# Zero padding for the routed attention written by GpSimd in the second lookup stage, buffers with other places, and one dummy exponential

## The edit

The five memsets of GpSimd leave their place after `xn_ready[4]`. Three go into three rounds of the second lookup, and that of `v2` behind the last tile of the single-head attention (`o1_ps`). So that the places are free then, the exponentials of the single-head attention and the sum of `both_cases` use ring slots 4 and 5, `w_qT` lies in `chosen`, and `q_even` and what follows it lie further back. ScalarE does one exponential on one number after `summed_T(3, 0)`.

```diff
-        w_qT = big[:, 0:D]
+        w_qT = chosen[:, 0:D]
...
-        o += 8 * CH
+        o = max(o + 8 * CH, 2 * SP + NT * D + 4 * SP)
...
 (second_lookup, at the end of round t)
                     if NT <= t - 2:
                         normalise_weights(t - 2)
+                    if t == NT + 3:
+                        nc.gpsimd.memset(mpad[:], 0.0)
+                    if t == NT + 4:
+                        pool.wait_ge(wnorm_ready, t - 1)
+                        link(nc.gpsimd.memset(q_even[head_rows[1], :, :].bitcast(FP32), 0.0))
+                    if t == NT + 5:
+                        nc.gpsimd.memset(q_odd[head_rows[0], :, :].bitcast(FP32), 0.0).then_inc(pads_zero, 1)
...
             nc.gpsimd.memset(w_thrice[:, :, :, 3, :], 0.0).then_inc(thrice_zero, 1)
+            pool.wait_ge(o1_ps, NT)
+            link(nc.gpsimd.memset(v2, 0.0))
             for k in range(2):
                 pool.wait_ge(rs_part, k + 1)
                 nc.gpsimd.partition_all_reduce(...)
-            pool.wait_ge(xn_ready[4], 1)
-            nc.gpsimd.memset(v2, 0.0)
-            link(nc.gpsimd.memset(mpad[:], 0.0))
-            link(nc.gpsimd.memset(q_even[head_rows[1], :, :].bitcast(FP32), 0.0))
-            nc.gpsimd.memset(q_odd[head_rows[0], :, :].bitcast(FP32), 0.0).then_inc(pads_zero, 1)
-            pool.wait_ge(pads_zero, 1)
             nc.gpsimd.memset(v2[:, :, :, K1:K1 + 1], 1.0).then_inc(pads_zero, 1)
...
 (look_and_attend; the transposes on TensorE read the same slots)
-                        nc.scalar.activation(mring[:, s % 2, 0:SEQ], ps[0:T, 0:SEQ], ACT.Exp,
+                        nc.scalar.activation(rings[:, 4 + s % 2, 0:SEQ], ps[0:T, 0:SEQ], ACT.Exp,
...
             summed_T(3, 0)
+            nc.scalar.activation(small[0:1, 62:63], ones1[:, 0:1], ACT.Exp)
             routed_setup()
...
 (both_cases)
-                whole = rings[:]...[:, 0:NT * D]...
+                whole = rings[:]...[:, 4 * SP:4 * SP + NT * D]...
```

More of the change, by code:

```diff
@@ L1224, in both_cases @@
                 dve.wait_ge(p1T_ps, NT)
-                whole = rings[:].rearrange("p r s -> p (r s)")[:, 0:NT * D].rearrange("p (t d) -> p t d", t=NT)
+                whole = rings[:].rearrange("p r s -> p (r s)")[:, 4 * SP:4 * SP + NT * D].rearrange("p (t d) -> p t d", t=NT)
                 link(nc.vector.tensor_tensor(whole, h[:], y[:], ALU.add))
@@ L1703, in look_and_attend @@
                             at = (3 + kt // 3) * BANK + (kt % 3) * T
-                            last = nc.tensor.transpose(ps[0:T, at:at + T], mring[:, u % 2, T * kt:T * (kt + 1)],
+                            last = nc.tensor.transpose(ps[0:T, at:at + T], rings[:, 4 + u % 2, T * kt:T * (kt + 1)],
                                                        ident[0:T, 0:T])
```

## The computation

```python
h = h + _L0_attn_ref(_layernorm(h), ...)          # 8 heads, softmax
h = h + _L0_ffn_ref(_layernorm(h), ...)           # product keys: top 16 of 64, twice, then top 16 of the sums
h = h + _L1_attn_ref(_layernorm(h), kernel)       # one head; the row with the least row sum is left out
h = h + _L1_ffn_ref(_layernorm(h), ...)           # routed attention

def _L1_ffn_ref(x, r_w1, r_b1, r_w2, r_b2, ...):
    logits = jax.nn.relu(x.mean(axis=1) @ r_w1 + r_b1) @ r_w2 + r_b2
    sel = jnp.argmax(jax.nn.softmax(logits, axis=-1), axis=-1)
    params = [(wq0, wk0, wv0, wo0), (wq1, wk1, wv1, wo1), (wq2, wk2, wv2, wo2)]
    for i, nkv in enumerate((8, 4, 1)):
        yi = gqa(x, *params[i], nkv)              # 8 query heads of 16, nkv key heads
        out = jnp.where((sel == i)[:, None, None], yi, out)
    return out
```

## Where the time went without the edit

| what | value |
|---|---|
| time, median of 3 | 1172.94 us (1170.08 to 1175.52) |
| time of the profiled execution | 1176.97 us |
| its span, slowest core (core 5) | 1175.1 us |
| span of the other cores | 1165.1 to 1168.2 us |
| busy PE, DVE, ACT, POOL | 81%, 80%, 57%, 12% |
| chain that ended last | PE 44%, DVE 40%, ACT 5%, issue 5%, POOL 2% |
| second lookup stage | about 772 to 906 us |
| GpSimd memset of `q_odd` (L684) | starts 950.14 us, 3.51 us |
| ScalarE table load before the routing's exponential (L858) | starts 943.96 us, 1.28 us |
| last step of the routing chain (L1293) | starts 954.25 us, 0.14 us |

### One profiled run, no edit

One profiled execution on the slowest core, in us unless ns is written; L12 is line 12 of the kernel. 1 busy time (PEld: TensorE's weight loads), 2 busy tenths in 40 slices (PEclk: granted clock), 3 DMA queues, 4 the chain that ended last, 5 costly groups with the idle time before them and its releaser, 6 DMA issues.

```text
span 1175.1 us, 17219 instructions; the slowest of 8 cores (1165.1 to 1175.1 us)
## 1 busy us (share of the span) xinstructions
PE 947.6 (81%) x5532; PEld 740.9 (63%) x5532; DVE 938.1 (80%) x3602; ACT 672.4 (57%) x987; POOL 139.4 (12%) x259
## 2 busy tenths in 40 slices
PE   2689999999999989989889977556654348889996
PEld 2578999999889877666667755323433324555554
DVE  1389999889787968889789988789999578877751
ACT  1288888888788868767667764132222031444443
POOL 0000000000000001032222213023533040000000
PEclk9899999999999999989889999676876568888887
DMA  4222012220222112022020200100000000000000
GB/s 109 67 54 55 15 41 55 54 49 7 55 54 55 24 32 54 10 47 55 1 54 1 55 1 4 21 4 2 0 1 1 1 0 1 1 1 1 1 7 12
DMA packets 27127, 31.21 MB, mean 27 GB/s; under 512 B 15555, under 2 KB 20766, under 8 KB 27038
## 3 DMA queue, kind: packets, MB, share of 16 engines
q1 hardware_dynamic: 25734, 29.01, 11.4%
q10 hardware_dynamic: 1304, 1.11, 0.3%
HBM read 4.36 MB, written 0.52 MB: 4 GB/s over the span
## 4 chain that ended last, share of the span: by engine, by line
PE 44%; DVE 40%; ACT 5%; issue 5%; POOL 2%; SPq 2%; DMA 1%; DVEq 0%; ACTq 0%
PE ps L1438 35%; PE ps L1644 6%; DVE stage L1165 4%; DVE rings L1079 4%; DVE top L1146 3%; DVE best L1163 3%; DVE rings L1076 3%; DVE sims L1143 2%; DVE stage L1366 2%; DVE sims L1122 2%; DVE pt_rest L1093 2%; POOL stage L619 2%; ACT pt_high L692 1%; DVE top L1118 1%; ACT rings L692 1%
## 5 line engine op out<-in xcount | busy, mean ns | idle before, releaser
L1079 DVE CUSTOM_DVE_ANT_0 rings<-rings 114x1025 f32<-114x1025 f32 x144 | 177.4, 1232 | 5.0
L692 ACT ACTIVATE rings<-ps 114x1026 f32<-114x1026 f32 (+1 forms) x146 | 150.1, 1028 | 45.2 <-PE ps L1477 23.6
L790 ACT ACTIVATE rings<-rings,rowmax 114x1025 f32<-114x1025 f32 x144 | 165.1, 1146 | 10.8 <-DVE rowmax L1079 10.7
L1644 PE MATMUL ps<-ident,rings 114*114 114x114 f32 x1296 | 151.8, 263 | 10.6 <-DVE pt_rest L1093 5.5
L1644 PEld LDWEIGHTS ps<-ident,rings 114*114 114x114 f32 x1296 | 135.8, 135 | 33.7 <-issue 25.6
L1438 PE MATMUL ps<-pt_whole,v_whole 114*128 114x342 f32 x432 | 140.7, 463 | 0.0
L887 ACT ACTIVATE big<-ps 114x684 f32<-114x684 f32 (+1 forms) x108 | 75.5, 739 | 102.4 <-PE ps L1438 101.4
L1366 DVE TENSOR_REDUCE stage<-ps 114x1 f32<-114x342 f32 (+1 forms) x216 | 99.1, 507 | 35.6 <-PE ps L1438 35.5
L1076 DVE TENSOR_SCALAR rings<-rings 114x1025 f32<-114x1025 f32 x144 | 101.9, 707 | 30.9 <-ACT rings L692 29.9
L619 POOL TENSOR_TENSOR stage<-top 114x16 f32<-114x16 f32 (+5 forms) x144 | 41.0, 322 | 651.4 <-DVE top L1126 569.4
L1438 PE MATMUL ps<-k_both,q_high 128*114 128x342 f32 x432 | 112.3, 369 | 5.8 <-DMA q_rest<-kq_rest 5.8
(11 more groups left out here) (260 smaller groups left out, 1735.2 us busy)
## 6 DMA issues: line engine op xcount, KB each, us to landing
q_high<-kq_high SPq DMA_DIRECT2D x32, 256.5 KB, 4.8
q_rest<-kq_rest SPq DMA_DIRECT2D x32, 256.5 KB, 4.9
k_both<-kq_high SPq DMA_DIRECT2D x16, 256.5 KB, 3.0
k_both<-kq_rest SPq DMA_DIRECT2D x16, 256.5 KB, 3.9
base<-in_position_table SPq DMA_DIRECT2D x1, 513.0 KB
w_vo<-in_L_attn_Wv ACTq DMA_DIRECT2D x1, 512.0 KB
w_o<-in_L_attn_Wo ACTq DMA_DIRECT2D x1, 512.0 KB
routes<-in_L_ffn_W_q SPq DMA_DIRECT2D x2, 256.0 KB
```

What stands on the lines that cost most here:

```text
L692: return nc.scalar.activation(dst, src, ACT.Copy)
L790: nc.scalar.activation(mring[:, u % 3, 0:SEQ], mring[:, u % 3, 0:SEQ], ACT.Exp, bias=rowmax[:, u % UNITS:u % UNITS + 1], scale=-1.0, accum ...
L1079: nc.vector.tensor_tensor_reduce(out=mring[:, s % 3, 0:SEQ], in0=ring[:, s % 3, 0:SEQ], in1=mring[:, s % 3, 0:SEQ], scale=-1.0 / math.sqrt ...
L1644: last = nc.tensor.transpose(ps[0:T, at:at + T], mring[:, u % 3, T * kt:T * (kt + 1)], ident[0:T, 0:T])
```

## Timing with the edit

Change in run time: -0.57%.

| | before | after |
|---|---|---|
| time, median | 1172.94 us (1170.08 to 1177.73, 7 runs) | 1167.25 us (1165.68 to 1191.1, 7 runs) |
| ratio after/before | | 0.9943, 95% interval 0.992 to 0.9965 |
| profiled execution, its span | 1176.97 us, 1175.1 us | 1168.54 us, 1166.7 us |
| median span of cores 0 to 3, 4 to 7 | 1166.9, 1166.3 us | 1160.4, 1163.6 us |

Two of the seven runs of after (1187.1 and 1191.1 us) were disturbed on one half of the cores and are not in the ratio. 0.57% of 1172.94 us is 6.7 us; the two medians in the table lie 5.7 us apart.

A forecast was written before the change was run, and what follows sets the result against it. The prediction took the routing chain of tiny VectorE, TensorE and ScalarE operations to set the end where the memsets stood, and VectorE to bound the second lookup. Sum: 1172.94 - 7.0 = 1165.9 us, range 1161.5 to 1170.5 us.

The forecast's parts named there:

- 7.0 us: Routing chain: three held VectorE operations at about 0.15 us each once the memsets are gone; 0.92 + 2.87 + 3.20 us come off.
- one kind of operation: Routing chain: VectorE tensor-scalar, SBUF to SBUF, more than one element, is held until the running GpSimd memset ends.
- The lookup takes the memsets for nothing: Second lookup: memsets of 3.94 and 3.51 us fit GpSimd's 5.45 us idle time; VectorE's maxima and replacements keep their durations.
- The strongest way to a slower kernel: Second lookup: memsets hold maxima and replacements too, adding up to 11.0 us, about 1176.9 us; slower by over 0.5%: 0.05.
- The candidates that came late: Second lookup, round of the first memset: next candidates about 2 us late, not felt by their reader a round later.
- 0.95 us that VectorE has to spare: The v2 memset's new place: it falls where VectorE has 0.95 us to spare.
- The dummy exponential is worth nothing: ScalarE: it moves a 1.28 us table load that would end about 0.3 us before the shortened chain needs it; counted as nothing.
- TensorE's clock: TensorE: the clock was left alone, with no term in the sum.
- the half per cent by which the prediction stated its chances: Whole kernel: faster by over 0.5% 0.62, within 0.5% 0.33, slower by over 0.5% 0.05.

## Review

### Why the prediction was right

**The main cause.** The kernel got faster, by 0.57% or 6.7 us of 1172.94, because GpSimd's memsets no longer run beside the routing chain. There they held three tensor-scalar operations of VectorE on three numbers until the running memset ended, for 1.07, 3.02 and 3.35 us in place of 0.22. With the memsets put back beside the chain, and all else of the change kept, these durations returned and the stretch from the last normalisation's transposes to the first build copy went from 11.84 back to 18.64 us.

**The size.** The prediction took 0.15 us, the price of the reciprocal beside them, for each of the three once free, and came to 7.0 us. That term was taken from another operation and was too small: they take 0.22 us, so the sum is 0.85 + 2.80 + 3.13 = 6.78 us, and the stretch lost 6.79 or 6.80 us on each of the 8 cores. The predicted 1165.9 us stand against 1167.25 measured, and the predicted 0.6% against a measured 0.57%.

**What is held.** The prediction read from one chain that it is one kind of operation: tensor-scalar, from SBUF to SBUF, on more than one element. Written with two tensor inputs, the same three operations took 0.15 us each, two of them wholly inside a running memset. A tensor-scalar on one element per partition took 0.21 us inside the memset of `mpad` (942.57 to 946.51 us in the kernel before, core 5), as in the changed kernel, where no memset runs beside it:

```profile
943.98 0.21 DVE L1274 TENSOR_SCALAR small<-token_sums 128x1 f32<-128x1 f32 x1 [3.42 <-ACT xnT L692]
```

One on 128 elements that reads PSUM kept its 0.35 us beside the memset of `mpad` in the second lookup. The Trainium skill, page "SBUF — State Buffer", section "Who interferes with whom", says that VectorE and GpSimd share a pair of SBUF ports as an exclusive lock, which a VectorE operation in a two-port mode needs (tensor-scalar is among those that can be in one), and one with two SBUF inputs needs only against a GpSimd instruction that reads SBUF. The traces agree on both: a memset reads nothing, and beside it tensor-tensor kept 0.15 us while tensor-scalar waited. No row shows in which mode an operation ran.

**The lookup takes the memsets for nothing.** Right. The strongest way to a slower kernel that the prediction named was that the maxima and replacements of the lookup would be held for 11.0 us; they kept 2.12 and 0.21 us, and the stage took 173.6 to 175.9 us (173.6 to 175.8 before). The candidates that came late behind the first memset were taken up by GpSimd's own slack, of which 1.39 us remained. For the memset of `v2` the prediction counted on 0.95 us that VectorE has to spare; the product and the sum beside it kept their 0.63 and 1.35 us. The stretch of the argmin behind it took 0.1 us more all the same, which the prediction had at nothing, and the cause is open.

**The dummy exponential is worth nothing.** Right: without it the routing's exponential had its table 0.46 us before its input (the prediction had about 0.3), and the kernel took 1165.81 us, ratio 0.9942, against 0.9943 with it.

**TensorE's clock.** The prediction counted on no change there. In the profiled executions the last attention took 210.0 to 215.9 us on the cores, before and after.

**What agreement in the total is worth.** By the ratio the gain is 6.7 us, by the two medians 5.7. That the first agrees with the stage to 0.1 us is partly luck, and its interval, 0.35% to 0.8%, doesn't settle whether the gain is over the half per cent by which the prediction stated its chances. The kernel with the memsets back beside the chain as well came out at 1.0032 of before, though its lookup lies within the range of before's and its routing stretch is 18.64 us again. The one with the memsets left beside the chain, but every tensor-scalar of the path on more than one element written with two inputs, lost 6.47 us of this stretch and came out at 0.9971, which is 3.4 us. The stretch is measured on 8 cores to 0.02 us; the total is that of the slowest core. The middle core (the median of an execution's eight spans, taken over all executions) is steadier: 1167.1 us in the kernel before, 1167.4 with the memsets back beside the chain, 1160.9 in the changed kernel and 1160.3 in the changed kernel without the dummy exponential; with the two-input forms it was 1162.7, which shows 4.3 of the 6.47 us. The rest is open.

### What to carry to other kernels

Look for tiny VectorE operations that last as long as what GpSimd does beside them: the chain of waits puts that time down to VectorE, though it waits, and the giveaway is that their ends fall together. Put GpSimd's memsets beside VectorE work that keeps its durations there (here maxima, replacements, two-input operations and reads of PSUM), or write the held operations with a broadcast second input. When some of a chain's held operations are freed, the next one of the kind meets the memset that is still running: three changed operations gave 3.3 us, five places changed gave 6.5.

### What the runs showed of the hardware

**A held operation doesn't slow down, it waits to the end.** In the kernel before, the memset of `q_even` ran from 946.57 to 950.08 us, and the tensor-scalar that had started at 947.08 ended at 950.10. With the chain's first three in another form, a later one and a later pair on 384 elements met memsets at other points, and lasted 2.03 and 2.70 us in place of 0.42 and 0.63. The first of these ended at 946.71 us, 0.22 us after the end of the memset of `q_even` (946.49), so it got through at the gap between two memsets. The memset behind it took 3.61 us in place of 3.51, on all 8 cores, which I read as the hold working the other way as well.

**The last attention has several lengths, and the granted clock differs with them.** From the first copy of the builds to the end, the same instructions took between 203.5 and 215.9 us on the cores of the six profiled executions, and most values lie near 203.5, 206.3, 210.1, 212.5 or 215.8 us; before and after the change they lay near 210 and 216. The windows of the kernel without the dummy exponential, core 3 (215.75 us) and core 6 (203.48 us), with busy times, granted clock (PEclk, as a share of full speed), DMA share and GB/s:

```profile
core 3: us, PE busy (x) PEld busy (x) DVE busy (x) ACT busy (x) POOL busy (x), PEclk, DMA share, GB/s
...
1010.00:1100.00 90.00, 84.08 (x530) 51.11 (x528) 67.48 (x161) 43.41 (x63) 0.00 (x0) 0.89 0.00 1
1100.00:1160.00 60.00, 51.69 (x326) 31.58 (x325) 24.19 (x56) 26.30 (x39) 0.00 (x0) 0.80 0.03 7
...
core 6: us, PE busy (x) PEld busy (x) DVE busy (x) ACT busy (x) POOL busy (x), PEclk, DMA share, GB/s
...
1010.00:1100.00 90.00, 82.18 (x553) 50.42 (x553) 70.73 (x168) 45.06 (x66) 0.00 (x0) 0.96 0.00 1
1100.00:1160.00 60.00, 40.03 (x293) 24.64 (x291) 19.16 (x46) 22.78 (x34) 0.00 (x0) 0.90 0.04 9
```

In the same 90 us, in which both run the last attention, the core with a granted clock of 0.96 issued 553 matmuls, the one with 0.89 only 530. Which core gets which differs from run to run, and the time is that of the slowest, so a change of 7 us is looked for under differences of up to 12. That is why the length of a stage on each core tells more here than the total. What decides the grant, these runs don't show.

**A table load cost 1.28 us and nothing more.** The Trainium skill, page "ScalarE: Activation LUTs", section "What ACT_TABLE_LOAD costs", gives 1283 ns and behind it a drain of about 1380 ns. The 1.28 us agree. The drain isn't to be seen here: on core 0 of after the load started at 924.41 us, 0.02 us after the end of the copy before it, and the dummy exponential, which waits for nothing, started at 925.70, right at its end.
